# A recurrent scan with LayerNorms and a gated MLP: loops over four blocks in place of two

## Chip, cores and metric

The kernel runs on one core of one Trainium2 chip. The metric is the device time of one execution in microseconds (us). Below, TensorE is PE in the rows (PEld is its weight load), VectorE is DVE, ScalarE is ACT, GpSimd is POOL and SyncE is SP.

## What is computed

Eight sequences of 512 tokens with 128 features. Cut to what matters:

```python
u, sp = x @ Wi.T + bi, x @ Ws.T + bs
def step(state, t):                    # 512 steps, one after the other
    state = tanh(state @ A.T + u[t] @ B.T) + sp[t]
    return state, state @ C.T
x1  = layernorm(x + ys @ Wo.T + bo)    # ys: the 512 outputs of step
h   = silu(x1 @ wg.T) * (x1 @ wu.T)    # int weights / 127, hidden size 384
out = layernorm(x1 + h @ wd.T)
```

All of it is float32. The scan is a chain: step t + 1 needs the tanh of step t.

## The kernel before

The 512 steps are cut into 32 blocks (`NBLK`) of 16 steps (`STEPS`); a block is 16 steps x 8 sequences = 128 columns. The products of x and the weights are folded ahead, so that one chain step is one product and one tanh. TensorE's `chain_step` adds `A_T` times the last tanh to eight columns of a PSUM bank that holds the block's x part already (`pre_even` and `pre_odd`, by turns), and ScalarE's `chain_tanh` makes the next `h` of it. TensorE waits for `h_ready` and ScalarE for `z_ready`, once in each step.

Everything else is put into the gaps of this chain by hand. A *period* is one block of the chain with the other work beside it, in a fixed place behind each of the 16 steps. On TensorE period k holds the x part of block k + 1 (`pre_x`, `pre_prev_x`, `pre_bias`), the last product of the first LayerNorm's input for block k - 1 (`mix_h`), the transpose of the normalised block (`turn_x1`, behind step 6), its gate and up products (steps 8 to 12) and the down product of block k - 2 (steps 1 to 4). VectorE does the two LayerNorms and the gating (`norm1`, `copy_x1T`, `norm2`, `hidden`), ScalarE the gate's tanh behind steps 10 to 12, GpSimd copies x (`copy_x`), SyncE stores a finished block (64 KB).

Each product is written by `mm` as four matmuls of 32 weight columns; each of these shows as two weight loads and two matmuls in the trace, so one `mm` is 8 + 8 instructions. A period has 33 such calls.

Each engine has its own program. The first and last periods are written out. The ones between are loops on the engine itself (`Fori`), whose body is two periods, one for each of the two banks; the value that a wait compares with, which grows with the block number, is computed by register instructions in the body. On TensorE the loop has 14 iterations (periods 3 to 30), on ScalarE 14 (blocks 2 to 29), on VectorE 13 (periods 4 to 29). VectorE's own steps are counted by one semaphore (`dve_step`) with the Python class `Counter`; `ahead` is its value at the loop. GpSimd and SyncE have loops of two blocks too.

Of the kernel before, what the change touches and what calls it, by code (L numbers as in the profile page):

```python
# [28 lines left out]
NBLK = SEQ // STEPS  # L29
# [19 lines left out]
def post_ln_recurrent_block(nc, x_t, w_chain, w_out, bo_row, w_gate_up, w_down, out):  # L49
# [7 lines left out]
    with ctx:  # L57
# [92 lines left out]
        def z(k, i, parity):  # L150

            at = i * BATCH
            if isinstance(k, int) and k == 0 and i == 0:
                return mix_bank[0][:, 0:BATCH]
            if isinstance(k, int) and k == 0 and at < HEAD:
                return pre[1][:, at:at + BATCH]
            return pre[parity][:, at:at + BATCH]
# [42 lines left out]
        LAST = NBLK - 1  # L200
# [3 lines left out]
        @block.sync  # L204
        def _(sp):
            sp.dma_start(wc[:, D:2 * D], w_chain[:, D:2 * D]).then_inc(bwi_loaded, 16)
            sp.dma_start(wc[:, 0:D], w_chain[:, 0:D]).then_inc(aws_loaded, 16)
            sp.wait_ge(bwi_loaded, 32)
            sp.wait_ge(aws_loaded, 32)
            a, b = X_CHUNKS[1]  # L210
            sp.dma_start(x_sb[:, a:b], x_t[:, a:b]).then_inc(x_loaded[1], 16)
            sp.dma_start(wo[:], w_out[:, :]).then_inc(wo_loaded, 16)
            sp.dma_start(bo_sb[:], bo_row[:, :]).then_inc(wo_loaded, 16)

            sp.wait_ge(h_ready, 4)
            sp.dma_start(wgu_int[:], w_gate_up[:, :]).then_inc(ffn_loaded, 16)
            sp.wait_ge(h_ready, 11)
            sp.dma_start(wd_int[:], w_down[:, :]).then_inc(ffn_loaded, 16)
            a, b = X_CHUNKS[2]
            sp.dma_start(x_sb[:, a:b], x_t[:, a:b]).then_inc(x_loaded[2], 16)  # L220
            sp.wait_ge(h_ready, 19)
            a, b = X_CHUNKS[3]
            sp.dma_start(x_sb[:, a:b], x_t[:, a:b]).then_inc(x_loaded[3], 16)

            def store(k, parity):
                sp.wait_ge(y_ready, k + 2)
                sp.dma_start(out[bass.ds(k * BLK, BLK), :], y[:, parity, :]).then_inc(y_stored[parity], 16)

            store(0, 0)
            store(1, 1)  # L230

            store(2, 0)
            store(3, 1)
            a, b = X_CHUNKS[4]
            sp.dma_start(x_sb[:, a:b], x_t[:, a:b]).then_inc(x_loaded[4], 16)
            with nc.sync.Fori(2, NBLK // 2 - 1) as j:
                store(j * 2, 0)
                store(j * 2 + 1, 1)
            store(LAST - 1, 0)
            store(LAST, 1)  # L240
            for parity in range(2):
                sp.wait_ge(y_stored[parity], 16 * (NBLK // 2))
# [73 lines left out]
        @block.scalar  # L316
        def _(act):
            a, b = X_CHUNKS[0]
            act.dma_start(wc[:, 2 * D:3 * D], w_chain[:, 2 * D:3 * D]).then_inc(bwi_loaded, 16)
            act.dma_start(wc[:, 3 * D:4 * D + 2], w_chain[:, 3 * D:4 * D + 2]).then_inc(aws_loaded, 16)  # L320
            act.dma_start(x_sb[:, a:b], x_t[:, a:b]).then_inc(x_loaded[0], 16)
            nc.scalar.preload_act_table(TANH)

            def chain_tanh(k, i, parity):
                act.wait_ge(z_ready, k * STEPS + i + 1)
                nc.scalar.activation(h[:, parity, i * BATCH:(i + 1) * BATCH],  # L326
                                     z(k, i, parity), TANH).then_inc(h_ready, 1)

            def gate_tanh(k, j):
                act.wait_ge(gate_ready, k + 1)  # L330
                nc.scalar.activation(th[:, j, :], gate_ps[:, j * BLK:(j + 1) * BLK], TANH,  # L331
                                     scale=0.5).then_inc(th_ready, 1)

            def period(k, parity, ffn=True):
                for i in range(STEPS):
                    chain_tanh(k, i, parity)
                    if ffn and 10 <= i < 10 + HT:
                        gate_tanh(k - 1, i - 10)

            period(0, 0, ffn=False)  # L340
            period(1, 1)
            with nc.scalar.Fori(1, NBLK // 2 - 1) as j:
                period(j * 2, 0)
                period(j * 2 + 1, 1)
            period(LAST - 1, 0)
            for i in range(STEPS):
                chain_tanh(LAST, i, 1)
                if 9 <= i < 9 + HT:
                    gate_tanh(LAST - 1, i - 9)

            def square_sums(n, rows, v):

                nc.scalar.activation(squares[0:rows, n, :], v, SQUARE, scale=D ** -0.5,
                                     accum_out=square_sum[0:rows, n, :]).then_inc(squares_ready, 1)


            act.wait_ge(gate_ready, LAST + 1)
            nc.scalar.activation(th[:, :, 0:EARLY], gate_ps[:, 0:HT * BLK].rearrange(
                "p (j n) -> p j n", j=HT)[:, :, 0:EARLY], TANH, scale=0.5).then_inc(th_ready, 1)

            act.wait_ge(mix_ready, LAST + 1)
            square_sums(0, LATE, late_sum)
            act.wait_ge(late_gate_ready, 1)
            nc.scalar.activation(raw_gate[:], late_gate.rearrange("p (j n) -> p j n", j=HT),
                                 COPY).then_inc(raw_copied, 1)

            act.wait_ge(gate_scaled, 1)
            nc.scalar.activation(th_late[:, 0, :], gate_late[:, 0, :], TANH, scale=0.5).then_inc(th_ready, 1)
            act.wait_ge(gate_scaled, 2)
            nc.scalar.activation(th_late[:, 1:HT, :], gate_late[:, 1:HT, :], TANH, scale=0.5).then_inc(th_ready, 1)  # L370

            act.wait_ge(down_ready, LAST + 1)
            square_sums(1, BLK, last_down[:, 0:D + 1])
# [3 lines left out]
        def _(pe):  # L377
# [28 lines left out]
            def keep_warm(columns):  # L406
                mm(warm_ps[:, 0:columns], warm[:, 0:128], warm[:, 0:columns], start=True, stop=True)
# [16 lines left out]
            def mix_bias(parity):  # L424
                mm(mix(parity), row0[:], out_bias[:, 0:D], start=True, stop=False)
# [42 lines left out]
            def period(k, parity, down_job=True):  # L468
                for i in range(STEPS):
                    chain_step(k, i, parity)  # L470
                    if not down_job and 1 <= i < 5:
                        keep_warm(WARM)
                    if i == 0:
                        mix_h(1 - parity)
                    if i == 1 and down_job:
                        residual(k - 2)
                    if 2 <= i < 2 + HT and down_job:
                        down(k - 2, i - 2)
                    if i == 5:
                        pre_x(k + 1, 1 - parity)  # L480
                    if i == 6:
                        turn_x1(k - 1, 1 - parity)
                    if i == 7:
                        pre_prev_x(1 - parity)
                    if i == 8:
                        if not down_job:
                            pe.wait_ge(weights_ready, 1)
                        gate(k - 1, 0)
                        gate(k - 1, 1)
                    if i == 9:  # L490
                        gate(k - 1, 2)
                    if 10 <= i < 10 + HT:
                        up(i - 10)
                    if i == 13:
                        pre_bias(1 - parity)
                    if i == 14:
                        mix_bias(parity)
                    if i == 15:
                        mix_x(parity)
# [55 lines left out]

            period(1, 1, down_job=False)
            period(2, 0)
            with nc.tensor.Fori(1, NBLK // 2 - 1) as j:
                period(j * 2 + 1, 1)
                period(j * 2 + 2, 0)  # L560

# [104 lines left out]
        def _(dve):  # L668
# [165 lines left out]
            ahead = Counter.at  # L834
            per_period = 2 * LN_OPS + 1

            def period(k, parity, stored):

                norm1(k - 1, 1 - parity)
                copy_x1T(k - 1, 1 - parity)  # L840
                norm2(k - 2, parity, stored)
                hidden(k - 1)

            with nc.vector.Fori(2, NBLK // 2 - 1) as j:
                Counter.at = (j - 2) * (2 * per_period) + ahead
                period(j * 2, 0, j - 1)
                period(j * 2 + 1, 1, j - 1)
            Counter.at = ahead + (NBLK - 6) * per_period
            period(LAST - 1, 0, NBLK // 2 - 2)


# [116 lines left out]
```

## Time and profile before

| | us |
|---|---|
| median of 3 runs | 292.65 (292.61 to 292.8) |
| the profiled execution | 292.58 |
| its span (first to last instruction) | 290.9 |
| TensorE busy (matmuls) | 260.9 (90%) |
| VectorE busy | 185.8 (64%) |
| ScalarE busy | 109.5 (38%) |
| GpSimd busy | 14.5 (5%) |

The busy shares are means over a very even span: each of 28 periods is the same work. A matmul's busy time is modelled and overlaps the next, so 90% doesn't say that TensorE is the limit; the chain of waits does. Register and branch instructions aren't counted as busy and have no rows of their own: they show only as idle time ahead of the instruction that follows them.

### The profile page before, as it was taken

What the parts mean: (1) busy time and instruction counts of PE and PEld (TensorE: products, weight loads), DVE (VectorE), ACT (ScalarE), POOL (GpSimd) and SP (SyncE); (2) the same over time, 40 slices, a digit from 0 to 9 for tenths busy, and PEclk for the clock granted to TensorE, in tenths of its full rate; (3) what the DMA queues carried; (4) which work ended last, traced back from release to release, by engine and by line L of the source; (5) the groups of instructions that cost most, each with busy time, mean ns of one, the idle gap of its engine ahead of it and who ended that gap; (6) DMA issues with size and microseconds to landing.
All of it is one profiled execution on the core that took longest, in us unless ns stands there. A gap on an engine that the chain in (4) does not pass through costs nothing.

```text
span 290.9 us, 20785 instructions
## 1 busy us (share of the span) xinstructions
PE 260.9 (90%) x8644; PEld 127.2 (44%) x8644; DVE 185.8 (64%) x840; ACT 109.5 (38%) x614; POOL 14.5 (5%) x54
## 2 busy tenths in 40 slices
PE   8889989999999999999999999999998999998995
PEld 4344444444444444444444444444444444444454
DVE  2356766676666676666676666676666676666644
ACT  2333333343343343343343343343343333333332
POOL 3000000000000000000000000000000000000022
PEclk9999999999999999999999999999999999999999
DMA  2310000230000000000000000000000000000000
GB/s 75 101 41 6 15 11 11 73 163 0 9 9 9 9 9 0 9 9 9 9 9 0 9 9 9 9 9 0 9 9 9 9 9 0 9 9 9 11 14 20
DMA packets 6355, 5.44 MB, mean 19 GB/s; under 512 B 705, under 2 KB 5954, under 8 KB 6210
## 3 DMA queue, kind: packets, MB, share of 16 engines
q1 hardware_dynamic: 5906, 4.98, 5.4%
q8 instruction: 14, 0.23, 0.3%
q10 hardware_dynamic: 432, 0.20, 0.3%
q14 instruction: 3, 0.02, 0.0%
HBM read 3.08 MB, written 2.10 MB: 18 GB/s over the span
## 4 chain that ended last, share of the span: by engine, by line
PE 60%; ACT 28%; issue 10%; DVE 0%; POOL 0%; POOLq 0%
ACT h L326 28%; PE pre_odd L383 26%; PE pre_even L383 26%; PE gate_ps L383 5%; PE warm_ps L383 1%; PE down_ps L383 1%; PE up_ps L383 0%; PE mix_even L413 0%; POOL root L298 0%; PE up_ps L420 0%; POOLq L57 0%; PE mix_even L383 0%; PE pre_odd L420 0%; PE warm_ps L420 0%; PE mix_even L420 0%
## 5 line engine op out<-in xcount | busy, mean ns | idle before, releaser
L326 ACT ACTIVATE h<-pre_odd 128x8 f32<-128x8 f32 x260 | 46.1, 177 | 87.9 <-PE pre_odd L383 87.9
L326 ACT ACTIVATE h<-pre_even 128x8 f32<-128x8 f32 x251 | 44.5, 177 | 84.8 <-PE pre_even L383 84.8
L383 PE MATMUL pre_odd<-h,wc 128*32 128x8 f32 x2080 | 64.6, 186 | 13.0
L383 PEld LDWEIGHTS pre_odd<-h,wc 128*32 128x32 f32 x2080 | 41.0, 108 | 79.2 <-ACT h L326 77.1
L383 PE MATMUL pre_even<-h,wc 128*32 128x8 f32 x2008 | 62.4, 187 | 12.7
L383 PEld LDWEIGHTS pre_even<-h,wc 128*32 128x32 f32 x2008 | 39.5, 108 | 77.7 <-ACT h L326 76.1
L383 PE MATMUL up_ps<-x_T,wgu 128*32 128x128 f32 x744 | 37.7, 274 | 0.0
L383 PE MATMUL down_ps<-wd,hid 128*32 128x128 f32 x744 | 37.3, 274 | 0.0
L383 PE MATMUL gate_ps<-x_T,wgu 128*32 128x128 f32 x744 | 29.4, 274 | 0.0
L761 DVE SCALAR_TENSOR_TENSOR gt<-th,gate_ps 128x384 f32<-128x384 f32 x31 | 17.2, 554 | 16.3 <-ACT th L331 16.2
L331 ACT ACTIVATE th<-gate_ps 128x128 f32<-128x128 f32 x93 | 25.3, 272 | 0.0
L276 POOL COPY x_blk<-x_sb 128x136 f32 (+1 forms) x31 | 9.3, 300 | 252.9 <-PE mix_odd L383 126.5
L717 DVE TENSOR_TENSOR rs<-rs 128x1 f32<-128x1 f32 x118 | 18.9, 160 | 4.7 <-DVE rs L722 0.3
L722 DVE SCALAR_TENSOR_TENSOR rs<-rs 128x2 f32<-128x2 f32 x118 | 19.0, 161 | 4.1
L767 DVE TENSOR_TENSOR hid<-gt,up_ps 128x384 f32<-128x384 f32 x31 | 17.1, 553 | 1.0
L383 PEld LDWEIGHTS gate_ps<-x_T,wgu 128*32 128x32 f32 x744 | 17.0, 112 | 0.0
L383 PEld LDWEIGHTS down_ps<-wd,hid 128*32 128x32 f32 x744 | 15.4, 113 | 0.2 <-issue 0.2
L383 PEld LDWEIGHTS up_ps<-x_T,wgu 128*32 128x32 f32 x744 | 15.3, 113 | 0.0
L693 DVE BATCH_NORM_AGGREGATE mv<-stats 128x2 f32<-128x6 f32 x59 | 10.7, 182 | 5.6
L710 DVE SCALAR_TENSOR_TENSOR rs<-rs 128x1 f32<-128x1 f32 x59 | 12.9, 219 | 2.1
L383 PE MATMUL pre_odd<-x_blk,prev_x_T 128*32 128x128 f32 x256 | 13.2, 279 | 0.0
L687 DVE BATCH_NORM_STATS2 stats<-mix_odd 128x6 f32<-128x128 f32 x15 | 4.5, 299 | 13.6 <-PE mix_odd L383 13.6
(153 smaller groups left out, 259.8 us busy)
## 6 DMA issues: line engine op xcount, KB each, us to landing
out<-y SPq DMA_DIRECT2D x32, 64.0 KB, 1.6
x_sb<-x_t SPq DMA_DIRECT2D x1, 1536.0 KB, 6.4
wgu_int<-w_gate_up SPq DMA_DIRECT2D x1, 384.0 KB, 3.0
x_sb<-x_t SPq DMA_DIRECT2D x1, 256.0 KB, 2.8
wd_int<-w_down SPq DMA_DIRECT2D x1, 192.0 KB, 2.4
wc<-w_chain SPq DMA_DIRECT2D x2, 64.0 KB, 2.4
wo<-w_out SPq DMA_DIRECT2D x1, 128.0 KB
x_sb<-x_t SPq DMA_DIRECT2D x1, 128.0 KB, 2.3
```

The lines of the kernel that those rows point to most:

```text
L276: nc.gpsimd.tensor_copy(x_blk[:, parity, :], x_sb[:, bass.ds(k * BLK - BATCH, BATCH + BLK)]).then_inc(x_blk_ready, 1)
L326: nc.scalar.activation(h[:, parity, i * BATCH:(i + 1) * BATCH], z(k, i, parity), TANH).then_inc(h_ready, 1)
L331: nc.scalar.activation(th[:, j, :], gate_ps[:, j * BLK:(j + 1) * BLK], TANH, scale=0.5).then_inc(th_ready, 1)
L383: last = nc.tensor.matmul(out[c:c + COLS, :], lhsT[:, c:c + COLS], rhs, start=start, stop=stop, skip_group_check=True)
L687: return signal(nc.vector.bn_stats(stats[:, n, :], v))
L693: return signal(nc.vector.bn_aggr(mv[:, n, :], stats[:, n, :]))
L710: signal(nc.vector.scalar_tensor_tensor(out=t, in0=r, scalar=nh, in1=r, op0=ALU.mult, op1=ALU.mult))
L717: return signal(nc.vector.tensor_tensor(t, rs[:, n, 2:3], r, ALU.mult))
L722: return signal(nc.vector.scalar_tensor_tensor(out=root_pair(n), in0=t.to_broadcast([BLK, 2]), scalar=1.5, in1=root_pair(n), op0=ALU.add, ...
L761: return signal(nc.vector.scalar_tensor_tensor(out=gt[:], in0=th[:], scalar=1.0, in1=tiles(gate_ps), op0=ALU.add, op1=ALU.mult))
L767: nc.vector.tensor_tensor(hid[:], gt[:], tiles(up_ps), ALU.mult).then_inc(hid_ready, 1)
```

## The change

On three engines the loop's body becomes four periods, written by a Python loop over `n`, and the number of iterations goes down: TensorE from 14 to 7, ScalarE from 14 to 7, VectorE from 13 to 6, where two periods (28 and 29) are left over and are written out behind the loop with constant numbers. The number of times that a loop jumps back to its start is one less than its iterations: 13, 13 and 12 before; 6, 6 and 5 now. The numbers of blocks, the order of the work, the waits and the data are the same, and so are the loops of GpSimd and SyncE.

```diff
@@ ScalarE
-            with nc.scalar.Fori(1, NBLK // 2 - 1) as j:
-                period(j * 2, 0)
-                period(j * 2 + 1, 1)
+            with nc.scalar.Fori(0, (NBLK - 4) // 4) as j:
+                for n in range(4):
+                    period(j * 4 + (2 + n), n % 2)
@@ TensorE
-            with nc.tensor.Fori(1, NBLK // 2 - 1) as j:
-                period(j * 2 + 1, 1)
-                period(j * 2 + 2, 0)
+            with nc.tensor.Fori(0, (NBLK - 4) // 4) as j:
+                for n in range(4):
+                    period(j * 4 + (3 + n), (n + 1) % 2)
@@ VectorE
-            with nc.vector.Fori(2, NBLK // 2 - 1) as j:
-                Counter.at = (j - 2) * (2 * per_period) + ahead
-                period(j * 2, 0, j - 1)
-                period(j * 2 + 1, 1, j - 1)
-            Counter.at = ahead + (NBLK - 6) * per_period
+            with nc.vector.Fori(0, (NBLK - 8) // 4) as j:
+                Counter.at = j * (4 * per_period) + ahead
+                for n in range(4):
+                    period(j * 4 + (4 + n), n % 2, j * 2 + (1 + n // 2))
+            Counter.at = ahead + (NBLK - 8) * per_period
+            for k in (LAST - 3, LAST - 2):
+                period(k, k % 2, k // 2 - 1)
```

What this does to TensorE's program shows where the body's second period ended (`x4` are the four matmuls of one `mm`; `L391 REGISTER_ALU` computes the value that the next chain step waits for):

```order
 L383 MATMUL mix_odd<-mix_x_T,x_blk 32x128 x4
 L391 ISA
+L383 MATMUL pre_even<-h,wc 32x8 x4
+L383 MATMUL mix_odd<-WoC_T,h 32x128 x4
+L391 REGISTER_ALU
+L383 MATMUL pre_even<-h,wc 32x8 x4
+L383 MATMUL down_ps<-idents,x_T 32x128 x4
+L391 REGISTER_ALU
+L383 MATMUL pre_even<-h,wc 32x8 x4
+L383 MATMUL down_ps<-wd,hid 32x128 x4
```

Two more periods of the same rows stand in the body ahead of the jump; nothing that was there changes its place among its neighbours. Only one kind of row is new, at one place early in the body, the register instruction of the wait in `residual` (L456):

```order
 L391 REGISTER_ALU
 L383 MATMUL pre_odd<-h,wc 32x8 x4
+L456 REGISTER_ALU
 L383 MATMUL down_ps<-idents,x_T 32x128 x4
 L391 REGISTER_ALU
```

That wait had a value at hand before, and now has one register instruction more ahead of it. In VectorE's program the body doubles in the same way (its rows have a register instruction ahead of nearly every step, since each waits for `dve_step`), and its loop ends as before:

```order
+L736 TENSOR_SCALAR y<-down_ps,mv,rs 128x128
+L760 REGISTER_ALU
+L761 SCALAR_TENSOR_TENSOR gt<-th,gate_ps 128x384
+L765 REGISTER_ALU
+L767 TENSOR_TENSOR hid<-gt,up_ps 128x384
 L844 REGISTER_ALU
 L844 COMPARE_AND_BRANCH
```

Here the jump stands behind the fourth `hidden` of the body instead of the second. In the loops as built, TensorE's body grows from 264 matmuls and 36 other instructions to 528 and 71, ScalarE's from 72 instructions to 142, VectorE's from 110 to 217.

## Rows read from the trace of the kernel before

**Rows 1.** The page: busy time by engine, and the chain that ended last, by engine.

```profile
PE 260.9 (90%) x8644; PEld 127.2 (44%) x8644; DVE 185.8 (64%) x840; ACT 109.5 (38%) x614; POOL 14.5 (5%) x54
...
PE 60%; ACT 28%; issue 10%; DVE 0%; POOL 0%; POOLq 0%
```

**Rows 2.** Chain in order of time, across a jump: start us, us, what.

```profile
82.39 0.29 PE pre_even L383 x8
82.68 0.02 issue
82.70 0.19 ACT h L326
82.89 0.05 issue
82.94 0.29 PE pre_odd L383 x8
```

**Rows 3.** The same view of the whole span: one product of each period.

```profile
26.39 0.46 PE gate_ps L383 x16
35.12 0.46 PE gate_ps L383 x16
43.84 0.46 PE gate_ps L383 x16
...
270.89 0.46 PE gate_ps L383 x16
```

**Rows 4.** Timeline, first weight loads behind two jumps: start, us, engine, ..., [idle before].

```profile
65.48 0.16 PEld L383 LDWEIGHTS pre_odd<-h,wc 128*32 128x32 f32 x8 [0.38 <-ACT h L326]
...
82.93 0.16 PEld L383 LDWEIGHTS pre_odd<-h,wc 128*32 128x32 f32 x8 [0.33 <-ACT h L326]
```

**Rows 5.** Windows: start, two iterations, end; PE, PEld, DVE, ACT, POOL busy (instructions), clock.

```profile
0.00:47.85 47.85, 42.80 (x1362) 20.53 (x1362) 25.98 (x111) 17.43 (x93) 3.43 (x22) 1.00 0.14 39
...
30.40:47.85 17.45, 15.86 (x532) 7.58 (x528) 11.77 (x54) 6.69 (x39) 0.60 (x2) 1.00 0.04 11
...
65.30:82.75 17.45, 15.81 (x532) 7.59 (x528) 11.76 (x54) 6.63 (x39) 0.60 (x2) 1.00 0.02 8
...
274.80:290.90 16.10, 11.98 (x426) 8.01 (x418) 6.91 (x27) 5.28 (x28) 3.28 (x6) 1.00 0.06 16
```

**Rows 6.** DMA queues, whole span: packets, MB, share of 16 engines.

```profile
q8 instruction: 14, 0.23, 0.3%
```

**Rows 7.** DMA queues, 0 to 48 us.

```profile
q8 instruction: 10, 0.16, 1.4%
```

**Rows 8.** DMA queues, 48 to 274 us: all there are.

```profile
q1 hardware_dynamic: 3744, 3.21, 4.4%
q14 instruction: 1, 0.01, 0.0%
```

**Rows 9.** DMA queues, 274 to 291 us.

```profile
q8 instruction: 4, 0.07, 1.7%
```

**Rows 10.** DMA issues: count, KB each, median us from issue to landing.

```profile
out<-y SPq DMA_DIRECT2D x32, 64.0 KB, 1.6
x_sb<-x_t SPq DMA_DIRECT2D x1, 1536.0 KB, 6.4
...
wc<-w_chain ACTq DMA_DIRECT2D x1, 64.0 KB, 2.1
```

**Rows 11.** Timeline of one period: VectorE's first step, and TensorE's steps 5 and 6.

```profile
92.22 0.30 DVE L687 BATCH_NORM_STATS2 stats<-mix_odd 128x6 f32<-128x128 f32 x1 [0.91 <-PE mix_odd L383]
...
94.39 0.25 PE L383 MATMUL pre_even<-h,wc 128*32 128x8 f32 x8
...
94.52 0.41 DVE L736 TENSOR_SCALAR x<-mix_odd,mv,rs 128x128 f32<-128x128 f32 x1
...
94.93 0.25 PE L383 MATMUL pre_even<-h,wc 128*32 128x8 f32 x8
...
95.02 0.41 PE L383 MATMUL mix_odd<-idents,x 128*32 128x128 f32 x8
```

## The prediction

> **What bounds the kernel now.** I read the page's busy shares first, then the chain that ended last, then that chain in order of time. TensorE is busy 90% of the span, but the chain names two engines: 60% TensorE, 28% ScalarE, 10% issue [rows 1]. In order of time it is one step repeated: a product of 0.29 us, a tanh of 0.19, and 0.07 of issue between them [rows 2], 0.55 us in all, from 82.39 to 82.94. The 512 steps of 0.545 us are 279 of the 290.9 us. So everything that TensorE or ScalarE puts between two steps beyond its gap adds to the time one to one, and everything inside the gap is free.
>
> Then I looked for what the loops cost today, since that is all the change can give back. The same product comes once in a period. From 26.39 to 43.84 the two periods take 8.73 and 8.72 us, and from 26.39 to 270.89 there are 28 periods in 244.50 us [rows 3]. With 8.72 for a period without a loss, 28 of them are 244.16, and 0.34 us are left for all 13 jumps of TensorE, the 13 of ScalarE and the 12 of VectorE together. Rows 4 show why. The first weight load behind a jump of TensorE (jumps stand ahead of the odd banks' periods) starts after 0.33 us of idle, which is the wait for the tanh that every step has; at another jump it is 0.38, so that 0.05 us came through. The jump just fits into the gap, and nothing of the gap is left over.
>
> Last I asked where the program itself comes from. One queue carries instructions and nothing else: 14 packets, 0.23 MB [rows 6], 16.4 KB each. They come as follows: 10 before 48 us [rows 7], none from 48 to 274 us [rows 8], 4 after 274 us [rows 9]. These are the two stretches in which TensorE runs code for the first time: up to the end of the loop's first iteration at 47.85 us, and behind the loop. TensorE executed 1362 + 1362 matmuls and weight loads in the one and 426 + 418 in the other [rows 5], 3568 together; 0.23 MB over these is 64 bytes each. By that the first stretch is 174 KB, 10.6 packets' worth, of which 10 came, and the last is 54 KB, 3.3 packets' worth, of which 4 came. So TensorE's program comes in pages of 16.4 KB, about 256 instructions, when it gets near them, once each; and for 13 jumps back no page came a second time.
>
> **The change, part by part.**
>
> *Fewer jumps.* TensorE jumps 6 times instead of 13. At 0.34 / 13 = 0.03 us each, the seven saved are worth 0.2 us. ScalarE's and VectorE's are in the same 0.34 and hide in their own waits: VectorE's first step behind its jump still waits 0.91 us for TensorE [rows 11], and ScalarE has most of a step (0.55 less 0.19 us) idle. The Trainium skill's page "Advanced Engine Details and Errata", section "Control Flow Timing", gives about 108 ns for a compare-and-branch; an estimate by it for seven bare ones is 0.76 us saved. The rows allow 0.2, as the jump is covered.
>
> *One register instruction more* in TensorE's body ahead of the residual's product. Step 5 has two of them today (for the chain and for x) and takes 94.39 to 94.93, 0.54 us, like any other [rows 11]. Cost nothing, hidden in the 0.33 us gap; without that cover it would be below 0.05 us x 7.
>
> *The two periods of VectorE that are now written out* have the same steps with fewer register instructions: nothing.
>
> *The longer body of TensorE.* One iteration is 532 + 528 instructions today [rows 5], with 36 register and other ones about 1,095: 70 KB, 4.3 pages. The new body is twice that: 2,112 + 71, about 2,183 instructions, 140 KB, 8.5 pages, and since it starts in the middle of a page it touches ten. What TensorE keeps must be larger than the five or six pages of today's body, because it jumped back 13 times without a fetch [rows 8]. Whether it keeps ten, no row says directly. But two things in the rows speak against a large store: the four last pages were not fetched in 226 us in which the queue had nothing to do, only when TensorE came to them [rows 8, 9]; and the ten first came one by one over 48 us [rows 7]. A store with room to spare had no reason to wait. I take it that the new body doesn't fit. Then at each jump back the page with the loop's start has been overwritten, and TensorE stands until it has come; the pages behind it come while the engine runs, as they do in the first 48 us, in which periods take the same 8.73 us [rows 3].
> The Trainium skill ("Runtime: NRT & Kernel Launch", section "Instruction fetch mechanics") says the same with a size: 128 KiB or 2048 instructions for TensorE, refilled in blocks of 16 KiB, and a taken branch whose target isn't there waits for a DMA. The page size agrees with the rows (16.4 KB); a body of 1,095 fits that and one of 2,183 doesn't. The same section speaks of a window of two pages for branches; the trace disagrees, since today's 4.3 pages went round 13 times with no fetch in 226 us.
>
> *The price of one such jump.* The trace of before doesn't show it. Not less than the transfer itself: four pages took 1.7% of 16 engines' 17 us, 4.6 us, so 1.1 us each [rows 9]. It is a request that someone waits for, so the time from issue to landing is nearest: 1.6 us for a store and 2.1 us for a load of 64 KB [rows 10]. I take the load, **2.1 us**. At most two of these in line, 4.2 us, in case the second page, which is wanted within 256 instructions (about 4 us by the rate of rows 5, less if the loop starts late in its page), is only asked for when the first has come. All of it is on the path: the gap is used up by the jump already [rows 4], no tanh can start without its product, and VectorE, GpSimd and SyncE wait behind the chain.
>
> **Sum.** Against the profiled execution, 292.58 us (1.7 outside of its 290.9 span; the median of the runs is 292.65): 292.58 - 0.2 + 6 x 2.1 = **305.0 us**. With 1.1 per jump it is 292.4 + 6.6 = 299.0, with 4.2 it is 292.4 + 25.2 = 317.6. A single stall can come on top: x's last load of 1536 KB takes 6.4 us [rows 10], and TensorE now meets new pages (one per 4 us) while it runs; a page that comes only at its end would be late by some 2.3 us, once: 320 at most.
>
> **The rivals.**
>
> *The store holds the body, or the fetch is started early enough to be hidden.* Then only the 0.2 us remain: 292.4, with 292.3 to 292.7 around it. For it: 13 jumps without a fetch today, and pages that come ahead of need in straight code without any loss. Against it: pages come only when TensorE gets near them, and a body of ten pages asks for nearly twice as many as are known to be kept. It decides at the body's size: if ten pages are kept, the time is not slower. Chance 0.13.
>
> *VectorE's loop falls out of its own store too.* Its body grows from 110 to 217 instructions, 7 to 14 KB at 64 bytes, and the other instruction queue brings pages of some 8 KB [rows 8]. If each of its 5 jumps waited 2.1 us, of which 0.9 is idle today [rows 11], 1.2 us would be late. In rows 11 VectorE's `x` is done at 94.93 and TensorE needs it behind step 6, which starts at that time (the transpose at 95.02): there is no slack, so 5 x 1.2 = 6.0 us would be added: 311.0. Against it: in 226 us of today's loop that queue brings a single page, so nothing is fetched again there, and the longer body would still lie in two or three such pages. Chance 0.06 (with the forecast's own stall).
>
> *Less than a page's transfer is seen,* because the page is asked for ahead of the jump: 292.8 to 299.0, chance 0.03. *More than 4.2 us per jump,* several pages awaited or TensorE's clock falling behind a pause (it is granted 1.00 throughout today, rows 5): above 318, chance 0.04.
>
> *A gain of over 0.2%* (0.6 us) needs more than all jumps cost now (0.34); only by bare branch costs as in the estimate above (291.8): 0.02.
>
> **How the numbers follow.** The forecast, ten pages not kept and a stall of 1.1 to 4.2 us at each of 6 jumps, has 0.72, with 305.0 as its time. A difference of 0.2%, about 0.6 us, is what a measurement here can tell from none. Slower: 0.72 + 0.06 + 0.03 + 0.04 = 0.85; the same: 0.13; faster: 0.02. The range of 298.5 to 320.0 takes in the forecast with both of its ends, the late page and VectorE's rival, 0.78, and the upper part of the short stall, together 0.8; what is left out is mostly the case that nothing changes.
>
> **What would show it.** In the changed kernel's trace: the instruction queue busy through the whole loop, 10 pages in each of 7 iterations instead of none, some 70 packets or over 1 MB in all (right), or 19 packets once (wrong: the body is kept). Idle time ahead of a `pre_odd` weight load of about 2.4 us instead of 0.33, six times, 35 us apart, each ending with "issue" and not with ScalarE's `h`; four periods plus the stall between them. Steps inside the periods still 0.545 us apart. VectorE's first step behind its jump still idle for TensorE. The prediction is wrong if the gate product comes every 8.73 us throughout, or if the stalls stand elsewhere than at TensorE's jumps.

## The result, and the profile after

The changed kernel takes **337.0 us** (336.57 to 337.7 in four runs) against 292.63 before: a ratio of 1.152, 95% interval 1.150 to 1.153. It is slower, as was forecast, by 44.4 us where 12.4 had been forecast, and the time lies 17 us above the range. The profiled execution took 337.16 us.

The page of the changed kernel: the span, busy shares, granted TensorE clock in 40 slices, the instruction queue (packets, MB, share of 16 engines) and the chain that ended last.

```profile
span 335.4 us, 20694 instructions
...
PE 271.2 (81%) x8644; PEld 135.8 (40%) x8644; DVE 185.6 (55%) x840; ACT 109.5 (33%) x614; POOL 14.6 (4%) x54
...
PEclk9999999767999879997899966999679997899999
...
q8 instruction: 84, 1.38, 1.8%
...
PE 58%; ACT 22%; issue 19%; DVE 0%; POOL 0%; POOLq 0%
```

The same 8644 matmuls run, and VectorE and ScalarE are as busy as before in us. "Issue" has grown from 10% to 19% of the chain [rows 1], the instruction queue brings 84 packets in place of 14 [rows 6], and the clock, 1.00 throughout before, is lower in six dips.

Where the time stands is said by the waits. Who waited for whom: us in total, times, longest.

```profile
ACT h L326 <- PE pre_odd L383: 129.1, 260, 4.7
...
ACT h L326 <- PE pre_even L383: 87.9, 251, 2.8
...
PE pre_odd L383 <- issue: 24.6, 6, 4.4
...
PE down_ps L383 <- issue: 10.4, 6, 1.9
...
PE pre_even L383 <- issue: 2.3, 1, 2.3
```

ScalarE's waits in the chain were 87.9 and 84.8 us on the page of before; now they are 129.1 and 87.9. The sum grew by 44.3 us, which is the whole difference of the spans (335.4 - 290.9 = 44.5). Three rows name what they wait for: TensorE stood for "issue" six times at `pre_odd`, 4.1 us each, six times at `down_ps`, 1.7 us each, and once at `pre_even`. There are six jumps back.

Timeline of TensorE across the first jump (start us, us, engine, line, operation, tiles, shapes, count, [idle before]).

```profile
68.07 0.41 PE L383 MATMUL mix_even<-mix_x_T,x_blk 128*32 128x128 f32 x8
72.20 0.29 PE L383 MATMUL pre_odd<-h,wc 128*32 128x8 f32 x8 [3.72 <-issue]
72.32 0.64 PE L383 MATMUL mix_even<-WoC_T,h 128*32 128x128 f32 x8
72.78 0.30 PE L383 MATMUL pre_odd<-h,wc 128*32 128x8 f32 x8
72.91 0.61 PE L383 MATMUL down_ps<-idents,x_T 128*32 128x128 f32 x2
75.10 0.43 PE L383 MATMUL down_ps<-idents,x_T 128*32 128x128 f32 x3 [1.58 <-issue]
```

`mix_x` is the last product of the body and `pre_odd` the first: the jump is between them, and this is the place that the first weight loads of rows 4 showed with 0.33 us. TensorE then runs 8 + 8 + 8 + 2 = 26 matmuls and about as many weight loads, some 54 instructions, and stops a second time **in the middle of one product**, where no semaphore is waited for. ScalarE's rows of the same stretch give the size of both in the chain:

```profile
68.30 0.18 ACT L326 ACTIVATE h<-pre_even 128x8 f32<-128x8 f32 x1 [0.37 <-PE pre_even L383]
72.55 0.18 ACT L326 ACTIVATE h<-pre_odd 128x8 f32<-128x8 f32 x1 [4.08 <-PE pre_odd L383]
73.15 0.18 ACT L326 ACTIVATE h<-pre_odd 128x8 f32<-128x8 f32 x1 [0.42 <-PE pre_odd L383]
75.88 0.18 ACT L326 ACTIVATE h<-pre_odd 128x8 f32<-128x8 f32 x1 [2.55 <-PE pre_odd L383]
```

An ordinary wait is 0.37, so this jump cost 3.7 + 2.2 us, and the steps behind it, at the lower clock shown below, 0.05 more each (0.42).

That TensorE waits for instructions is seen in the DMA queues. From the page that ends the second jump's first stall to the one that ends the third's, 110.6 to 152.1 us:

```profile
q8 instruction: 11, 0.18, 1.9%
```

Eleven pages for one iteration, where [rows 8] had none in 226 us. Ten are those that the body touches: 54 instructions ahead of a page's end, eight pages of 256, and a rest of 81. The eleventh is the page behind the body's end, which is brought in although the jump goes back. And in the 4.0 us around one stall, 109.6 to 113.6 us (slices of 0.1 us):

```profile
GB/s 0 0 0 0 0 0 0 0 0 0 164 0 0 0 0 0 0 0 0 0 0 0 0 0 0 0 0 0 0 0 0 0 0 0 0 0 0 0 0 0
...
q8 instruction: 1, 0.02, 2.6%
```

One page, which starts at about 110.6, lasts 2.6% of 16 x 4.0 us = 1.7 us, and so is there at about 112.3; TensorE's last product started at 109.59, and the next at 113.97. So about 1 us goes before the page starts, 1.7 in its transfer, and 1.6 more until TensorE runs on.

The lower clock, in windows of the first iteration behind a jump (start and length; PE, PEld, DVE, ACT, POOL busy with counts; granted clock; DMA share; GB/s):

```profile
70.00:80.00 10.00, 6.22 (x152) 3.74 (x156) 3.36 (x18) 1.59 (x9) 0.00 (x0) 0.50 0.01 3
80.00:109.50 29.50, 26.75 (x896) 12.71 (x887) 19.93 (x91) 11.60 (x66) 0.90 (x3) 1.00 0.05 13
```

Behind the stall TensorE has 1.2 of its 2.4 GHz until about 80 us, then the full clock again.

### The profile page after: what moved, and what is told of

Same layout as the page of the kernel before. It is cut to its first block, busy times and chain, and to the rows that moved or that the text cites. A ratio compares the mean times of both kernels' runs of the same rounds, so it can differ in the third digit from the quotient of the medians.

```text
span 335.4 us, 20694 instructions
## 1 busy us (share of the span) xinstructions
PE 271.2 (81%) x8644; PEld 135.8 (40%) x8644; DVE 185.6 (55%) x840; ACT 109.5 (33%) x614; POOL 14.6 (4%) x54
## 4 chain that ended last, share of the span: by engine, by line
PE 58%; ACT 22%; issue 19%; DVE 0%; POOL 0%; POOLq 0%
PE pre_even L383 23%; ACT h L326 22%; PE pre_odd L383 20%; PE gate_ps L383 5%; PE down_ps L383 5%; PE mix_even L383 2%; PE warm_ps L383 1%; PE up_ps L383 1%; PE pre_odd L420 0%; PE mix_even L413 0%; POOL root L298 0%; POOLq L57 0%; PE up_ps L420 0%; PE warm_ps L420 0%; PE mix_even L420 0%
## 5 line engine op out<-in xcount | busy, mean ns | idle before, releaser
L383 PE MATMUL pre_odd<-h,wc 128*32 128x8 f32 x2080 | 68.6, 191 | 34.8 <-issue 24.6
L326 ACT ACTIVATE h<-pre_odd 128x8 f32<-128x8 f32 x260 | 46.1, 177 | 129.1 <-PE pre_odd L383 129.1
L383 PEld LDWEIGHTS pre_odd<-h,wc 128*32 128x32 f32 x2080 | 45.4, 115 | 99.9 <-ACT h L326 71.7
L326 ACT ACTIVATE h<-pre_even 128x8 f32<-128x8 f32 x251 | 44.5, 177 | 87.9 <-PE pre_even L383 87.9
L383 PE MATMUL down_ps<-wd,hid 128*32 128x128 f32 x744 | 42.8, 301 | 0.0
L383 PE MATMUL gate_ps<-x_T,wgu 128*32 128x128 f32 x744 | 31.2, 287 | 0.0
L383 PE MATMUL down_ps<-idents,x_T 128*32 128x128 f32 x248 | 17.7, 303 | 10.4 <-issue 10.4
L687 DVE BATCH_NORM_STATS2 stats<-mix_even 128x6 f32<-128x128 f32 x15 | 4.5, 298 | 38.3 <-PE mix_even L383 38.3
L754 DVE COPY x_T<-mix_even 128x128 f32<-128x128 f32 x16 | 4.7, 291 | 24.4 <-PE mix_even L383 24.4
L383 PEld LDWEIGHTS gate_ps<-x_T,wgu 128*32 128x32 f32 x744 | 18.0, 117 | 0.1
L383 PEld LDWEIGHTS down_ps<-wd,hid 128*32 128x32 f32 x744 | 17.8, 121 | 0.2 <-issue 0.2
L383 PE MATMUL pre_even<-x_blk,prev_x_T 128*32 128x128 f32 x240 | 14.6, 322 | 0.0
```

What stands on the lines that cost most here:

```text
L383: last = nc.tensor.matmul(out[c:c + COLS, :], lhsT[:, c:c + COLS], rhs, start=start, stop=stop, skip_group_check=True)
L687: return signal(nc.vector.bn_stats(stats[:, n, :], v))
L754: nc.vector.tensor_copy(x1_T[:], x1T(parity)).then_inc(x1T_copied, 1)
```

## Experiments

Eleven kernels ran, each beside the kernel before (292.7 to 292.9 us on those chips). The theory in all: TensorE's store of instructions doesn't keep the long body, and each jump back waits for pages.

### Whose loop is it? TensorE alone, and the two others alone

In the first, only TensorE's loop is that of the change; in the second, only the loops of ScalarE and VectorE are.

```diff
 # TensorE alone: the kernel before, and
-            with nc.tensor.Fori(1, NBLK // 2 - 1) as j:
-                period(j * 2 + 1, 1)
-                period(j * 2 + 2, 0)
+            with nc.tensor.Fori(0, (NBLK - 4) // 4) as j:
+                for n in range(4):
+                    period(j * 4 + (3 + n), (n + 1) % 2)
 # the others alone: the changed kernel with these lines the other way round
```

> Only TensorE's loop has four periods; ScalarE and VectorE keep two. Theory (TensorE's body no longer fits into its instruction store, each of 6 jumps waits for pages): all of the loss, about 337 us, and the instruction queue with about 84 packets. Rival (the longer loops of ScalarE or VectorE miss their own stores): about 292.6, 14 packets.

> The reverse: ScalarE and VectorE over four, TensorE over two. Theory: nothing is lost and at most 0.2 us won, 292.4 to 292.7. Rival (their stores): well above 300.

Measured: 336.45 us (ratio 1.149, 1.146 to 1.152) with TensorE's loop alone, and 292.76 us (1.000, 0.999 to 1.001) with the two others. The instruction queue of TensorE alone, then of the others alone:

```profile
q8 instruction: 84, 1.38, 1.8%
```

```profile
q8 instruction: 14, 0.23, 0.3%
```

All of the loss is TensorE's, and the rival on VectorE's store falls: its longer body costs nothing that can be measured.

### What is the second stall? The loop moved to the start of a page

The six warm-up products at the very start become thirteen of the same total width. That adds 56 instructions ahead of the loop and changes nothing in it.

```diff
-            for columns in (496, 496, 496, 496, 496, 288):
+            for columns in (213,) * 12 + (212,):
                 keep_warm(columns)
```

> The changed kernel, with the warm-up ahead of the chain cut into 13 products in place of 6 (the same 2768 columns, 56 instructions more), so that TensorE's loop starts about 2 instructions behind a page's start instead of 54 ahead of its end. Theory: the second stall of each jump (2.2 us idle 54 instructions behind it, some 2.7 with what the lower clock adds) is the wait for the next page, and with 254 instructions ahead of it, some 4 us, that page is there in time: 6 x 2.3 to 2.7 less, 321 to 323 us, one stall of some 4.3 us per jump. Rival (the second stall is a waiting period of the jump itself, or the products' own waits): about 337, with the second stall at the same step.

Measured: 319.06 us (1.090, 1.088 to 1.092), 18 us less than the changed kernel. TensorE across its second jump, in the timeline:

```profile
104.86 0.41 PE L383 MATMUL mix_even<-mix_x_T,x_blk 128*32 128x128 f32 x8
108.98 0.25 PE L383 MATMUL pre_odd<-h,wc 128*32 128x8 f32 x8 [3.72 <-issue]
109.06 0.60 PE L383 MATMUL mix_even<-WoC_T,h 128*32 128x128 f32 x8
109.52 0.30 PE L383 MATMUL pre_odd<-h,wc 128*32 128x8 f32 x8
109.65 0.63 PE L383 MATMUL down_ps<-idents,x_T 128*32 128x128 f32 x8
110.12 0.30 PE L383 MATMUL pre_odd<-h,wc 128*32 128x8 f32 x8
```

The product that was cut in two now runs as one (x8), and only the first stall is left, 22.4 us of "issue" in six of them. So the second stall is the next page, wanted 54 instructions behind the jump and still on its way. In the changed kernel its packet can be seen, from 72.2 us, where TensorE ran on, to 75.2 us (slices of 0.075 us):

```profile
GB/s 0 0 0 0 0 0 218 0 0 0 0 0 0 0 0 0 0 0 0 0 0 0 0 0 0 0 0 0 0 0 0 0 0 0 0 0 0 0 0 0
...
q8 instruction: 1, 0.02, 1.8%
```

It starts at about 72.7, half a microsecond after TensorE entered the page ahead of it, lasts 1.8% of 16 x 3.0 us = 0.9 us, and TensorE runs on at 75.10, 1.5 us after that. With the loop at a page's start the instruction queue brings 78 packets in place of 84, one less for each jump, as the body now touches nine pages. A little more than expected was won (319 and not 321 to 323), as the single stall beside x's load became smaller too (ScalarE's longest wait for `pre_even` is 0.8 us there, and 2.8 in the changed kernel). The steps at half the clock are 0.60 us (109.52 to 110.12) in place of 0.545.

### Per jump or per page? A loop of fourteen periods

```diff
-            with nc.tensor.Fori(0, (NBLK - 4) // 4) as j:
-                for n in range(4):
-                    period(j * 4 + (3 + n), (n + 1) % 2)
+            with nc.tensor.Fori(0, 2) as j:
+                for n in range(14):
+                    period(j * 14 + (3 + n), (n + 1) % 2)
```

> TensorE's loop has fourteen periods and 2 iterations, so 1 jump back in place of 6. Theory (the price is per jump): 292.4 + 1 x 7 + 3 for the one late page beside x's last load = 302 us. Rival (the price is per page brought in, as the whole body of 28 periods is fetched in any case, about as many packets as in the changed kernel): about 337.

Measured: 299.64 us (1.023, 1.021 to 1.025). The instruction queue, and the timeline across the only jump:

```profile
q8 instruction: 71, 1.16, 1.6%
```

```profile
157.59 0.30 PE L383 MATMUL pre_odd<-h,wc 128*32 128x8 f32 x8 [3.28 <-issue]
...
160.40 0.43 PE L383 MATMUL down_ps<-idents,x_T 128*32 128x128 f32 x3 [1.48 <-issue]
```

Nearly as many pages as in the changed kernel (71 and 84), and a sixth of the loss. The price is per jump; it is somewhat smaller here, and the time is 2.4 us below what was expected.

### No loop at all, and the stall at 60 us

All 28 periods of TensorE written out; in the second run x's last load also goes out in four pieces.

```diff
-            with nc.tensor.Fori(0, (NBLK - 4) // 4) as j:
-                for n in range(4):
-                    period(j * 4 + (3 + n), (n + 1) % 2)
+            for k in range(3, LAST):
+                period(k, k % 2)
 # second run, SyncE (GpSimd waits for 64 in place of 16):
-            store(0, 0)
...
-            a, b = X_CHUNKS[4]
-            sp.dma_start(x_sb[:, a:b], x_t[:, a:b]).then_inc(x_loaded[4], 16)
+            for k in range(4):
+                store(k, k % 2)
+                at = a + k * piece
+                sp.dma_start(x_sb[:, at:at + piece], x_t[:, at:at + piece]).then_inc(x_loaded[4], 16)
```

> TensorE's 28 periods written out, no loop on it at all; some 65 pages of instructions are fetched, each once. Theory (only a jump to a page that is gone stalls; straight code is brought ahead in time): no stall but the one beside x's last load, 292.3 + 3 = 295.3. Rival (fetching itself costs): 320 or more.

> As the run before, and x's last load of 1536 KB is cut into four of 384 KB, one behind each of the first four stores. Theory (the single stall of 2.4 us at 60 us is a page that waits behind that load): it is gone or below 0.7 us, 292.3 to 293. Rival (it is part of the loop's first pass or of the page itself): 295, with the stall at the same place.

Measured: 294.44 us (1.006, 1.004 to 1.008), and with x in pieces 292.51 us (0.999, 0.998 to 1.000). The timeline at 60 us, of the first run:

```profile
61.18 0.23 PE L383 MATMUL pre_even<-h,wc 128*32 128x8 f32 x4
62.85 0.20 PE L383 MATMUL pre_even<-h,wc 128*32 128x8 f32 x2 [1.44 <-issue]
```

and of the run with x in pieces:

```profile
61.20 0.25 PE L382 MATMUL pre_even<-h,wc 128*32 128x8 f32 x8
61.28 0.62 PE L382 MATMUL gate_ps<-x_T,wgu 128*32 128x128 f32 x16
```

67 pages were brought in both, each once, and none was late but the one beside the load of 1536 KB. In the changed kernel that stall was the 2.3 us of `pre_even`. Straight code costs TensorE nothing here, and what the jumps themselves cost before, 0.2 us or so, can't be told from nothing.

### What does the store keep? A shorter body, at two places

`mm_halves`, which the kernel has already, writes a product as two matmuls of 64 weight columns in place of four of 32. With it for all products of the loop outside of the chain, the four periods have about 1,640 instructions. The first run has only that; the second has the 56 instructions of warm-up ahead as well.

```diff
-            def period(k, parity, down_job=True):
+            def period(k, parity, down_job=True, beside=mm):
+                nonlocal other
+                other = beside
 # and in pre_x, pre_prev_x, pre_bias, mix_*, turn_x1, gate, up, residual, down:
-                mm(...)
+                other(...)
 # the loop:
-                    period(j * 4 + (3 + n), (n + 1) % 2)
+                    period(j * 4 + (3 + n), (n + 1) % 2, beside=mm_halves)
```

> The changed kernel, with every product of TensorE's loop outside of the chain written as two matmuls of 64 weight columns in place of four of 32, the same result: the body has about 1,640 instructions (6.4 pages) in place of 2,183. It starts 54 instructions ahead of a page's end, so that it touches 8 pages and asks for a ninth at its end. Theory (a store of some 8 pages, into which the page behind is brought as soon as a page is entered): the ninth takes the first one's place, and the stalls of some 7 us per jump stay: 330 to 340. Rival (what counts is that the body is shorter than the store): no stall, 292.3 to 295.

> The same shorter body, with 56 more instructions of warm-up ahead, so that it starts behind a page's start, touches 7 pages and asks for an eighth. Theory: all of it is kept, no fetch in the loop but the first pass, 292.3 to 293; at most 3 us more if a page of the first pass is late beside x's last load. Rival (a store smaller than 8 pages): as the changed kernel, above 315.

Measured: 448.71 us (1.532, 1.529 to 1.536) and 300.14 us (1.025, 1.023 to 1.026). Granted clock and instruction queue of the first:

```profile
PEclk9999996555555555555555555555555555555559
...
q8 instruction: 70, 1.15, 1.1%
```

and the instruction queue of the second:

```profile
q8 instruction: 16, 0.26, 0.3%
```

By the fetches the theory holds: 56 instructions ahead of the loop decide whether all pages come in every iteration (70) or once (16). The difference is 54 / 6 = 9 pages for each jump: the eight that the body touches and the one behind it. Both times miss what was expected, each for a reason of its own. In the first the clock fell to half at the first jump and came back only in the last of the 40 slices, behind the loop. Its windows of 130 to 186 us, and those of the second run:

```profile
130.00:186.00 56.00, 53.50 (x746) 32.20 (x748) 22.42 (x106) 12.54 (x72) 0.91 (x3) 0.50 0.02 7
```

```profile
130.00:186.00 56.00, 56.00 (x1228) 36.81 (x1224) 36.43 (x169) 20.65 (x119) 2.10 (x7) 1.00 0.02 7
```

So the first says nothing on the price of a jump. In the second the step with two gate products behind it is longer, 143.42 to 144.19, 0.77 us:

```profile
143.42 0.25 PE L383 MATMUL pre_odd<-h,wc 128*32 128x8 f32 x8
143.60 0.66 PE L422 MATMUL gate_ps<-x_T,wgu 128*64 128x128 f32 x8
144.19 0.25 PE L383 MATMUL pre_odd<-h,wc 128*32 128x8 f32 x8
```

Two runs separate this. One has the halves in a loop of two periods on TensorE, as in the kernel before (the other engines keep four). The other keeps the gate's products as they were (about 1,735 instructions).

```diff
 # halves, two periods
-                period(j * 2 + 1, 1)
-                period(j * 2 + 2, 0)
+                period(j * 2 + 1, 1, beside=mm_halves)
+                period(j * 2 + 2, 0, beside=mm_halves)
 # four periods from a page's start, gate as it was
-                last = other(gate_ps[...], ...)
+                last = mm(gate_ps[...], ...)
```

> The kernel before (loops of two periods on TensorE, four on the others) with the products outside of the chain in halves, as in the two runs before. Theory (the 7.5 us that the long body in halves lost with no fetch in its loop are the halves' own: two gate products behind step 8 make that step 0.77 us in place of 0.545, in each of 28 periods): 299.5 to 300.3, step 8 again 0.77. Rival (they are a price of the long loop): 292.6.

> TensorE over four periods from a page's start, in halves but for the gate's three products, which stay as four matmuls each: some 1,735 instructions, 6.8 pages, so that 7 are touched and an eighth is asked for. Theory: every page is kept and no step is longer: 292.4 to 293.3 (0.5 us for a page beside x's last load in it), no packet of instructions from about 75 us to the loop's end. Rival (a loop of four periods costs something in itself, or the store keeps fewer than 6.8 pages): 300 or more.

Measured: 299.66 us (1.023, 1.022 to 1.025), so the halves alone cost those 7 us (the same step is 0.77 us there too, 98.23 to 99.00); and 293.76 us (1.004, 1.002 to 1.005), half a microsecond above what was expected, with four periods in a loop. Its DMA queues from 75 to 275 us, all there are:

```profile
q1 hardware_dynamic: 3168, 1.44, 2.4%
q14 instruction: 2, 0.02, 0.0%
```

No page for TensorE in 200 us of a loop over four blocks. The last run takes the 56 instructions ahead of it away again, and nothing else:

```diff
-            for columns in (213,) * 12 + (212,):
+            for columns in (496, 496, 496, 496, 496, 288):
```

> The run before (1,735 instructions, halves but for the gate) without the 56 added instructions ahead, nothing else changed: the body starts 54 instructions ahead of a page's end, touches 8 pages and asks for a ninth. Theory (a page is kept until the eighth one behind it is brought in): 10 fewer cycles of grace, so each of 6 jumps finds its page gone: 10 packets or so in an iteration, stalls of 3.7 to 4.4 and 1.5 to 2.3 us. The time is 335 to 342 us where the clock comes back between jumps, as in the changed kernel, and about 440 where it stays at half, as in the run with all products in halves. Rival (what counts is the body's length, not where it lies in its pages): 293 to 294 us, no fetch in the loop.

Measured: 357.38 us (1.221, 1.214 to 1.227). The clock and the instruction queue on its page, and TensorE's waits for instructions:

```profile
PEclk9999999959997599977999779995555555599999
...
q8 instruction: 70, 1.15, 1.3%
...
PE pre_odd L383 <- issue: 27.1, 12, 3.6
```

and the first jump in its timeline:

```profile
70.34 0.30 PE L383 MATMUL pre_odd<-h,wc 128*32 128x8 f32 x8 [3.37 <-issue]
```

The same body, 64 us slower for where it lies in its pages. The time fell between the two expected: the clock came back after four jumps and stayed at half for a long stretch behind the fifth. The two stalls are 27.1 / 6 = 4.5 us per jump, less than the 5.2 to 6.7 expected; the rest of the 64 us goes mostly with the lower clock. What the expectation calls "cycles of grace" no run shows. With seven pages touched and an eighth asked for, all is kept (16 packets); with eight and a ninth, all nine come again for each jump ((70 - 16) / 6). That fits a store of eight pages of 256 instructions in which the newest page takes the oldest one's place, and into which the page behind the running one is brought as soon as that one is entered; the store's size itself was not tried further.

## Why the prediction was right and wrong

*The bound, and the jumps saved.* Right, as far as the runs can tell. The steps inside the periods stayed 0.545 us at the full clock (0.6 behind a stall), what TensorE lost went into ScalarE's waits one to one (44.3 us of 44.5), and seven jumps fewer were worth nothing that shows. The estimate of 0.76 us from the Trainium skill's branch times ("Advanced Engine Details and Errata", "Control Flow Timing") was not seen: with no jump of TensorE left at all the kernel took 292.51 us, 0.2 below that before, at the edge of what the runs can tell.

*The body doesn't fit.* Right, and shown: by TensorE's loop alone, by the eleven packets in an iteration, and by the shorter body that is kept or lost with its place. The reason given from the rows doesn't carry it, though. Pages that come only when TensorE gets near them say nothing of the store's size: where eight pages are kept, the five or six of the body before left room, and still the last four came only behind the loop. As far as the step rested on that, it came out by luck. The Trainium skill's 2048 instructions ("Runtime: NRT & Kernel Launch", "Instruction fetch mechanics") agree with eight pages kept. A body shorter than that isn't safe: one of some 1,735 instructions was lost, because pages that it only grazes and the page asked for behind it count too. The window of two pages that the same section of the Trainium skill has for branches is contradicted again, by 1,735 instructions going round with no fetch.

*The price of a jump.* This step failed, and the forecast's size with it. I took 2.1 us from the 64 KB loads of [rows 10], and 4.2 as the upper end for two pages in line. Measured in the changed kernel: 4.1 us for the first page (24.6 / 6), some 2.3 for the second by ScalarE's waits behind the six jumps (2.6 to 2.8 less 0.37), and the rest of (129.1 - 87.9) / 6 = 6.9 us per jump, some 0.5, at the lower clock. Three things had been missing. A page took 1.7 us on the queue (at the second jump), but about 1 us passed before it started and 1.6 after it had come, so that it is no load of 64 KB. The second page, which I had as an upper end only, was the rule, since the loop starts 54 instructions ahead of a page's end and the page behind is asked for only when the first is entered; moving the loop took 18 us away. And the two stalls add up behind one another, each nearly whole. 6 x 6.9 = 41.2 us, with 3.1 in the other bank's waits, the single late page above all (2.3 of standing still, then its lower clock).

*The late page beside x's load.* Right: forecast as some 2.3 us that could come on top, once; TensorE stood 2.3 us, and it went away with the load in pieces.

*The rivals.* The store that holds the body would have been right for a body of 1,735 instructions from a page's start. VectorE's store: wrong, nothing lost with its loop over four. More than 4.2 us per jump, which had a chance of 0.04, is what happened, and the two reasons given there, several pages and the clock, are both in it. The range was too narrow because its upper end was made of transfers only.

## What to carry to other kernels

Before a loop's body is made longer, count its instructions in pages of the instruction queue and see from the queue's packets whether a loop runs with no fetch; here seven pages and the one behind them were kept, and beyond that each jump back cost some 7 us, 35 times what seven saved jumps could give. Where a long body can't be avoided, straight code cost nothing here once no large load stood in its way, few long iterations cost less than many, and where a loop starts in its page can decide as much as its length (293.76 and 357.38 us with one body). A price for a stall that the trace doesn't show should not be bounded by the transfer alone, but have room for the asking, the restart and what the engine's clock does meanwhile.

## Not expected

The clock: behind stalls of 4 us TensorE was granted 1.2 GHz, and in the changed kernel 2.4 GHz again after 7 to 10 us (0.50 in the windows of 70 to 80 and of 114.3 to 121 us, 1.00 from 80 to 109.5). It was also 0.50 from 63.0 to 66.4 us, behind the late page's 2.3 us. With the products in halves it stayed at 1.2 GHz from the first jump to the end of the loop, though TensorE was busy for 53.5 of 56 us in the window shown; with the gate's products whole it came back behind four jumps, and late behind another. What decides this is left open; no run took it apart. With the products in halves a step took 0.85 us at 1.2 GHz (144.60 to 145.45), where the changed kernel's took 0.6: TensorE's own work was the bound and no longer the chain, and the loss behind one stall lasted for the whole loop.
